# A gated cross-attention block with quantised FFN: all loads ahead of the first transposing transfer, and the bq and bo biases moved off TensorE

## The diff under test

All x, context and weight loads are issued by the sync queue before the first transpose. bo's load moves to the sync queue; the bias rows' loads, their placing, and bq's load move to ScalarE's queue. bq is added by ScalarE while it spreads q (eight activations instead of four). bo, scaled by the gate, is added to the attention's x tiles by one accumulating transfer per batch. The zeroing of `probsT0` is a function of its own, still called right after `zeros`. The written order of the work of all engines is new; sizes and buffers stay as they were.

```diff
     IDLE = 1
+    BLANKS = 5
+
+    IDLE = 0
...
+            def load_bo():
+                sp.dma_start(bo_rows[:, :], bo[None, :].broadcast_to([P, D])).then_inc(bo_in, 16)
...
-            load_ctx(); load_w(0); load_square(wo_sb, Wo, wo_in); load_x(0); load_w(1); load_w(2); load_w(3)
-            load_x(1); load_other_ctx(); load_square(wk_sb, Wk, wk_in); place_biases(); load_x(6); turn_w(0)
-            turn_w(1); load_square(wq_sb, Wq, wq_in); load_x(2); turn_x(0); load_x(7); turn_w(2); turn_w(3); load_x(3)
-            turn_x(1); load_x(4); turn_h(0); load_x(5); turn_h(1); load_x(10); turn_x(2); load_x(8); turn_h(2)
...
+            load_ctx(); load_bo(); load_w(0); load_square(wo_sb, Wo, wo_in); load_x(0); load_w(1); load_x(1)
+            load_other_ctx(); load_w(2); load_x(6); load_square(wk_sb, Wk, wk_in); load_square(wq_sb, Wq, wq_in)
+            load_w(3); load_x(2); load_x(7); load_x(3); load_x(4); load_x(5); load_x(10); load_x(8); load_x(9)
+            load_x(11); turn_w(1); turn_w(0); turn_w(2); turn_x(0); turn_w(3); turn_x(1); turn_h(0); turn_h(1)
...
+            def add_bo(b):
+                pool.wait_ge(gbo_done, 1)
+                pool.wait_ge(rowsn_done, b + 1)
+                pool.dma_start(xin[:, ROWS_TILE[b]:ROWS_TILE[b] + 2, :], gated_bo[:, None, :].broadcast_to([P, 2, D]),
+                               accum_op=ALU.add).then_inc(bo_added[b], 16)
...
-            constants(); load_rows(); split_biases(); add_means(1); rstd_x(0); att_rstd(0); rstd_x(1); add_means(2)
-            att_rstd(1); add_means(3); rstd_x(2); add_means(4); add_means(5); rstd_x(3); rstd_x(4); att_rstd(2)
-            add_means(8); add_means(9); att_rstd(3); rstd_x(5); rstd_x(6); rstd_x(7); rstd_x(8)
+            constants(); split_biases(); add_means(1); rstd_x(0); rstd_x(1); att_rstd(0); att_rstd(1); add_means(2)
+            add_bo(0); add_means(5); add_means(4); att_rstd(2); add_bo(1); add_means(9); add_means(8); att_rstd(3)
+            rstd_x(2); add_means(3); rstd_x(3); add_bo(2); rstd_x(4); add_bo(3); rstd_x(5); rstd_x(6); rstd_x(7)
+            rstd_x(8)
...
-                    last = mm(q_ps[:, c, :], bq_row[:, c * P:(c + 1) * P], ones_f[:, :], start=False, stop=True)
...
-                    mm(wo_ps[:, t, :], ones_f[:, 0:P], bo_rows[0:1, :], start=True, stop=False)
...
+            def load_rows():
+                act.dma_start(fc_rest[:, 0, :], b_fc.rearrange("(q m) -> q m", m=64)).then_inc(bias_in, 16)
+                act.dma_start(proj_rest[:, 0, :], b_proj.rearrange("(q m) -> q m", m=64)).then_inc(bias_in, 16)
+
+            def place_biases():
+                act.wait_ge(blank, IDLE + 1)
+                act.wait_ge(bias_split, 12)
+                for i in range(3):
+                    act.dma_start(bias3[32 * i:32 * i + 1, 0:HID], fc_parts[:, i, :]).then_inc(bias3_in, 16)
+                    act.dma_start(bias3[32 * i:32 * i + 1, HID:HID + D], proj_parts[:, i, :]).then_inc(bias3_in, 16)
...
+            def scale_bq():
+                act.wait_ge(masks_done, 1)
+                act.wait_ge(bkv_in, 48)
+                for c in range(KC):
+                    last = run(bq_mask[:, c, :], query_mask[:, :], ACT.Copy, scale=bq_sb[:, c:c + 1])
+                last.then_inc(bq_done, 1)
...
-                for j in range(4):
-                    last = run(qdiag[:, :, :, j, :], q_ps[:, :, :].rearrange("p c (n r) -> p c n r", r=32), ACT.Copy,
-                               scale=query_mask[:, j:j + 1])
+                for c in range(KC):
+                    for j in range(4):
+                        last = run(qdiag[:, c, :, j, :], q_ps[:, c, :].rearrange("p (n r) -> p n r", r=32), ACT.Identity,
+                                   bias=bq_mask[:, c, j:j + 1], scale=query_mask[:, j:j + 1])
...
             def att_residual(b):
                 rows = xin[:, ROWS_TILE[b]:ROWS_TILE[b] + 2, :]
-                dve.wait_ge(rowsn_done, b + 1)
+                dve.wait_ge(bo_added[b], 16)
```

More of the change, by code:

```diff
@@ L101, in build @@
         idle = sb("idle", [P, 512], BF16)
-        ones_f = sb("ones_f", [1, ROWS])
         wq_sb, wk_sb, wv_sb, wo_sb = (sb(n, [P, KC, D]) for n in ("wq_sb", "wk_sb", "wv_sb", "wo_sb"))
-        bk_sb, bv_sb = (sb(n, [P, KC]) for n in ("bk_sb", "bv_sb"))
-        bq_row = sb("bq_row", [1, D])
+        bk_sb, bv_sb, bq_sb = (sb(n, [P, KC]) for n in ("bk_sb", "bv_sb", "bq_sb"))
+        bq_mask = sb("bq_mask", [P, KC, 4])
         bo_rows, gated_bo = sb("bo_rows", [P, D]), sb("gated_bo", [P, D])
@@ L173, in build @@
         x_in, ctx_rows_in = sems("x_in", len(SEGS)), sems("ctx_rows_in", 2)
-        wk_in, wq_in, wv_in, wo_in, bkv_in, bq_in, bo_in, gates_in, bias_in = (
-            sem(n) for n in ("wk_in", "wq_in", "wv_in", "wo_in", "bkv_in", "bq_in", "bo_in", "gates_in", "bias_in"))
+        wk_in, wq_in, wv_in, wo_in, bkv_in, bo_in, gates_in, bias_in = (
+            sem(n) for n in ("wk_in", "wq_in", "wv_in", "wo_in", "bkv_in", "bo_in", "gates_in", "bias_in"))
         w_in = sems("w_in", 4)
-        x1_in = sems("x1_in", len(SEGS))
+        x1_in, bo_added = sems("x1_in", len(SEGS)), sems("bo_added", B)
         stored = sems("stored", 2)
@@ L186, in build @@
             sem(n) for n in ("ctxT_tr", "ctxT_sb", "mean_mm", "mean_sb", "resm_mm", "res_done"))
-        a_bn_done, a_mv_done, a_ve_done, a_rstd_done, a_shift_done, rowsn_done, rowsT_tr, rowsT_sb = (
-            sem(n) for n in ("a_bn_done", "a_mv_done", "a_ve_done", "a_rstd_done", "a_shift_done", "rowsn_done", "rowsT_tr",
-                             "rowsT_sb"))
+        a_bn_done, a_mv_done, a_ve_done, a_rstd_done, a_shift_done, rowsn_done, bq_done, rowsT_tr, rowsT_sb = (
+            sem(n) for n in ("a_bn_done", "a_mv_done", "a_ve_done", "a_rstd_done", "a_shift_done", "rowsn_done", "bq_done",
+                             "rowsT_tr", "rowsT_sb"))
         k_mm, kT_sb, v_mm, v_sb, q_mm, qT_sb = (sem(n) for n in ("k_mm", "kT_sb", "v_mm", "v_sb", "q_mm", "qT_sb"))
@@ L192, in build @@
             sem(n) for n in ("score_mm", "max_done", "exp_done", "rden_done", "probs_done", "pT_tr", "pT_sb"))
-        att_mm, att_sb, wo_mm, resa_done = (sem(n) for n in ("att_mm", "att_sb", "wo_mm", "resa_done"))
+        att_mm, den_mm, den_inverted, att_divided, att_sb, wo_mm, resa_done = (
+            sem(n) for n in ("att_mm", "den_mm", "den_inverted", "att_divided", "att_sb", "wo_mm", "resa_done"))
         x1_done, mv_done, ve_done, rstd_done, shift_done, xn_done = (
@@ L234, in load_square @@
                 sp.dma_start(a[:, :, :], source.rearrange("(c p) n -> p c n", p=P)).then_inc(arrived, 16)
[L236 to L241, removed]
             def turn_w(u):
@@ L272, in store @@
                 sp.dma_start(out_tiles[b, :, first:first + k, :], result[:, s % 2, t:t + k, :]).then_inc(stored[s % 2], 16)
-            load_ctx(); load_w(0); load_square(wo_sb, Wo, wo_in); load_x(0); load_w(1); load_w(2); load_w(3)
-            load_x(1); load_other_ctx(); load_square(wk_sb, Wk, wk_in); place_biases(); load_x(6); turn_w(0)
-            turn_w(1); load_square(wq_sb, Wq, wq_in); load_x(2); turn_x(0); load_x(7); turn_w(2); turn_w(3); load_x(3)
-            turn_x(1); load_x(4); turn_h(0); load_x(5); turn_h(1); load_x(10); turn_x(2); load_x(8); turn_h(2)
[L278 to L283, removed]
+            load_ctx(); load_bo(); load_w(0); load_square(wo_sb, Wo, wo_in); load_x(0); load_w(1); load_x(1)
+            load_other_ctx(); load_w(2); load_x(6); load_square(wk_sb, Wk, wk_in); load_square(wq_sb, Wq, wq_in)
+            load_w(3); load_x(2); load_x(7); load_x(3); load_x(4); load_x(5); load_x(10); load_x(8); load_x(9)
+            load_x(11); turn_w(1); turn_w(0); turn_w(2); turn_x(0); turn_w(3); turn_x(1); turn_h(0); turn_h(1)
+            turn_h(2); turn_x(2); turn_h(3); turn_h(4); turn_h(5); turn_x(3); turn_h(6); store(0); turn_h(7)
+            turn_h(8); store(1); turn_h(9); turn_x(4); store(2); turn_h(10); turn_h(11); turn_h(12); turn_h(13)
+            turn_h(14); turn_h(15); store(3); turn_x(5); store(4); turn_h(16); turn_h(17); turn_x(6); turn_h(18)
+            turn_h(19); store(5); turn_h(20); turn_h(21); turn_h(22); store(6); store(7); turn_x(7); turn_h(23)
+            turn_h(24); turn_h(25); turn_h(26); turn_x(8); turn_h(27); store(8); turn_h(28); turn_h(29); turn_h(30)
+            store(9); turn_h(31); store(10); store(11)
             for s in (NS - 2, NS - 1):
@@ L305, in constants @@
                                         base=DH - 1, pattern=[[DH, 4]], channel_multiplier=-1).then_inc(const_done, 1)
-                for a, value in ((ones_b, 1.0), (ones_f, 1.0), (minus_half, -0.5), (eps, EPS)):
+                for a, value in ((ones_b, 1.0), (minus_half, -0.5), (eps, EPS)):
                     nc.gpsimd.memset(a[:, :], value).then_inc(filled, 1)
[L308 to L314, removed]
+                pool.wait_ge(filled, 7)
             def split_biases():
@@ L442, in project_q @@
```

(136 more changed lines are left out.)

57 lines of the change are left out of this document (removed).

## The program it belongs to

```python
# x: 4 x 1024 x 256, ctx: 4 x 154 x 256, all float32; 16 heads of depth 16
n = layernorm(x)
qh, kh, vh = heads(n @ Wq + bq), heads(ctx @ Wk + bk), heads(ctx @ Wv + bv)
logits = qh @ kh.T * 0.25
b = (i >= j - 154 + 1024)            # query i, key j
p = softmax(logits * b - 1e10 * (1 - b))
x = x + tanh(g_xattn) * ((p @ vh) @ Wo + bo)
# block_quant: blocks of 32 along K share the exponent of their largest value, 3 mantissa bits
n = layernorm(x)
h = gelu(block_quant(n) @ block_quant(w_fc).T + b_fc)         # 256 -> 1024
x = x + tanh(g_ffn) * (block_quant(h) @ block_quant(w_proj).T + b_proj)
```

## Where the time went without the edit

| | before |
|---|---|
| median of 3 runs (lowest to highest) | 223.76 us (223.33 to 226.68) |
| the profiled execution's time | 225.06 us |
| its span | 223.3 us |
| VectorE (DVE) busy | 196.4 us, 88% |
| TensorE (PE) busy | 177.8 us, 80% |
| ScalarE (ACT) busy | 128.8 us, 58% |
| GpSimd (POOL) busy | 35.9 us, 16% |
| VectorE busy in 0 to 40 us | 27.84 us |
| mean granted TensorE clock | 0.881 |

### Profiler output for the unedited kernel

One profiled execution on the slowest core, in us unless ns is written; L12 is line 12 of the kernel. 1 busy time (PEld: TensorE's weight loads), 2 busy tenths in 40 slices (PEclk: granted clock), 3 DMA queues, 4 the chain that ended last, 5 costly groups with the idle time before them and its releaser, 6 DMA issues.

```text
span 223.3 us, 3826 instructions
## 1 busy us (share of the span) xinstructions
PE 177.8 (80%) x1269; PEld 112.0 (50%) x1269; DVE 196.4 (88%) x447; ACT 128.8 (58%) x367; POOL 35.9 (16%) x65
## 2 busy tenths in 40 slices
PE   7544659987298999769999983999997899909743
PEld 2222457544164755546675562565666455505522
DVE  7459696899988999999998999995599999899981
ACT  2201355779999645669836969763398953511200
POOL 7073114243037000202004100000200000300000
PEclk9885556999679999958999999699999999976978
DMA  4994946986861955752330454270042455226673
GB/s 107 253 359 106 226 146 119 188 167 141 143 156 48 155 118 141 115 124 48 109 81 1 93 143 95 48 189 3 0 98 47 94 144 141 47 47 164 144 165 118
DMA packets 62223, 26.99 MB, mean 121 GB/s; under 512 B 48243, under 2 KB 61915, under 8 KB 62203
## 3 DMA queue, kind: packets, MB, share of 16 engines
q1 hardware_dynamic: 58026, 23.45, 43.5%
q0 software_dynamic: 3072, 3.02, 8.8%
q10 hardware_dynamic: 1104, 0.27, 0.5%
HBM read 8.11 MB, written 4.19 MB: 55 GB/s over the span
## 4 chain that ended last, share of the span: by engine, by line
DVE 34%; PE 28%; issue 12%; ACT 9%; DMA 7%; POOL 7%; SPq 2%; DVEq 0%; POOLq 0%; ACTq 0%
DVE h_amax L898 6%; PE fc_ps L526 5%; DVE hqi L916 5%; ACT probs L645 4%; DVE hq L925 4%; DMA proj_rest<-in_L_ffn_b_proj 4%; PE fc_ps L524 3%; PE upper L507 3%; DMA xin<-in_x 2%; DVE neg_max L804 2%; DVE probs L822 2%; DVE xqi L884 2%; POOL rstd L344 2%; PE y_ps L543 2%; PE lower L443 2%
## 5 line engine op out<-in xcount | busy, mean ns | idle before, releaser
L679 ACT ACTIVATE h<-fc_ps 128x512 f32<-128x512 f32 x64 | 38.2, 633 | 27.5 <-PE fc_ps L526 27.2
L543 PE MATMUL y_ps<-wprojT,hqT 128*128 128x256 bf16 x256 | 38.1, 299 | 7.7 <-DMA hqT<-hq 7.7
L916 DVE TENSOR_TENSOR hqi<-h,h_inv 128x1024 int16<-128x1024 f32 x32 | 39.1, 1222 | 0.0
L526 PE MATMUL fc_ps<-wfcT,xqT 128*128 128x512 bf16 x128 | 39.1, 386 | 0.0
L898 DVE TENSOR_REDUCE h_amax<-h 128x32 f32<-128x1024 f32 x32 | 39.0, 1218 | 0.0
L543 PEld LDWEIGHTS y_ps<-wprojT,hqT 128*128 128x128 bf16 x256 | 26.7, 106 | 15.5 <-DMA hqT<-hq 9.8
L524 PE MATMUL fc_ps<-bias,ones_b 96*128 96x512 bf16 x64 | 25.2, 393 | 3.2 <-ACT h L679 3.1
L925 DVE TENSOR_TENSOR hq<-hqi,h_pow 128x1024 bf16<-128x1024 int16 x32 | 22.1, 689 | 0.0
L342 POOL TENSOR_TENSOR ve<-mv,eps 128x4 f32<-128x4 f32 (+1 forms) x9 | 5.5, 611 | 101.6 <-DVE mv L846 101.6
L669 ACT ACTIVATE xn<-xin,shift,rstd 128x256 f32<-128x256 f32 x32 | 16.9, 609 | 5.3 <-DVE shift L852 5.3
L526 PEld LDWEIGHTS fc_ps<-wfcT,xqT 128*128 128x128 bf16 x128 | 12.8, 100 | 12.5 <-issue 1.1
(11 more groups left out here) (137 smaller groups left out, 340.2 us busy)
## 6 DMA issues: line engine op xcount, KB each, us to landing
xin<-in_x SPq DMA_DIRECT2D x8, 256.0 KB, 4.0
xin<-in_x SPq DMA_DIRECT2D x4, 512.0 KB, 4.8
xin<-res_mean POOLq DMA_DIRECT2D x4, 512.0 KB, 6.4
out<-result SPq DMA_DIRECT2D x8, 256.0 KB, 2.4
out<-result SPq DMA_DIRECT2D x4, 512.0 KB, 3.2
wfc_raw<-in_L_ffn_w_fc SPq DMA_DIRECT2D x2, 512.0 KB, 9.4
wproj_raw<-in_L_ffn_w_proj SPq DMA_DIRECT2D x2, 512.0 KB, 11.7
xin<-res_mean POOLq DMA_DIRECT2D x3, 256.0 KB, 4.5
```

Of the source, the lines that this page charges most:

```text
L526: last = mm(fc_ps[i][:, :], xqT[:, s % 2, KC * t + c, :], wfcT[:, 4 * i:4 * i + 4, c, :], start=False, stop=(c == KC - 1))
L543: last = mm(y, hqT[:, n % TBUF, c, :], wprojT[:, c, :], start=False, stop=(c == HC - 1))
L679: run(h[:, n % HBUF, i * HALF:(i + 1) * HALF].rearrange("p (n w k) -> p n k w", w=BLK, k=PAIR), fc_ps[i][:, :].rearrange("p (n k w) -> p n ...
L916: tt(pairs(hqi[:, n % 2, :]), pairs(h[:, n % HBUF, :]), over_block(h_inv[:, n % HBUF, :]), ALU.mult)\
```

## Measured

Change in run time: +5.1%.

The changed kernel takes 235.69 us (median of 4 runs, 235.25 to 237.25) against 223.82 us before: a ratio of 1.051, with a 95% interval of 1.046 to 1.056. It is slower, and outside the range forecast. Every ratio is taken between the undisturbed executions of a run and of the kernel before on the same chip, and the profile of the run with bo back on TensorE, the only one of a disturbed execution, is read as a hint only.

The account below looks back on a forecast made before the run. VectorE, busy 196.4 of 223.3 us, was taken to bound the kernel. Minus 3 us at the start, minus 2 us in the attention and 1 us from freed queue slots sum to minus 6 us: 217.8 us, range 212.5 to 223.5.

Parts of the forecast that it names:

- the sum: Whole kernel: gains from VectorE's 27 us of idleness, at the start, in the attention and mid-kernel, total minus 6 us.
- the accumulating bo transfer should be done long before its reader: In the attention: the new transfer that adds bo was expected to land well before its result is needed; no size given.
- Gain at the start: Start of kernel: VectorE's waits for bo rows (2.9 us) and first attention rows (2.1 us) shrink to about 2 us together: minus 3 us.
- Gain in the attention: Attention: bq and bo products leave TensorE, some 2.5 us per batch; counts only at the residual's 3.5 us wait: minus 2 us.
- ScalarE's price: Attention: eight half-size spreads of q replace four of 529 ns on ScalarE, estimated at 0.7 us more.
- Another 1 us from free queue slots in the middle: Mid-kernel: queue slots freed where x loads stood between the transposes may give another 1 us.
- The slow case named: Weight transposes queue behind about 3 MB more x loads; first fc product 8 us late, 229 us; slower by over 2%: 0.12.

## Afterwards

### Why the prediction was wrong

**The main cause.** The change is slower because the new order of GpSimd's queue sends eight accumulating transfers (2816 KB: five of 256 KB and three of 512 KB) in a burst at 36 to 50 us, and the transpose of x's slot 1, which TensorE needs next, shares the DMA engines with them. That transpose took 14.6 us instead of 3.2 us; TensorE stood still for 13.2 us, up to 60.8 us, and VectorE, which needs TensorE's next result, for 10.7 us, up to 64.4 us, and 10.7 us is nearly all of the 11 us by which the span grew. With the burst broken up, and the order of all other engines left as it was, the ratio to the kernel before fell from 1.051 to 1.021 (1.016 to 1.027); with two more transfers kept away from a second transpose, to 1.0045 (0.9995 to 1.0095). The longest transpose of x went from 14.6 to 6.3 to 3.3 us in these steps. Issuing the transpose 5.8 us earlier into the same burst left it at 14.2 us.

**The step that failed** is in the sum: it counts what the waits of the kernel before can give back, and puts nothing against it for GpSimd's queue. Of the new transfers of that queue the forecast said only that "the accumulating bo transfer should be done long before its reader". That was true of the reader, since VectorE never waits for it, and beside the point: the forecast asked who reads the transfer, not what the transfer runs beside. The new order of GpSimd's work, which stands in the diff, was taken as neutral. It was not: in the kernel before, the variances between the transfers, whose inputs GpSimd waits for (5.1 and 2.8 us in this stretch), left three transfers from 36 to 50 us; the new order has eight, from 35.7 to 49.2 us.

The early loads are not the cause by themselves. In the kernel before, GpSimd also waited 23.7 us for late x loads, of which 21.0 us kept two later transfers apart, at 54.0 and 89.4 us. With the loads early and the old order of GpSimd kept, these waits shrank to 1.4 us and the ratio was 0.9999 (0.996 to 1.004); the new order with the late loads was not tried. Nor is it the added bo transfers alone: with bo back on TensorE, and six transfers left in the burst, the ratio stayed at 1.053 and the longest transpose of x still took 9.6 us. Why the 5 us by which it was shorter gained nothing there is open.

The Trainium skill, page "DMA: Bandwidth & Descriptors", section "Queues, rings and completion order", says that each DMA engine takes turns between the queues that have work for it, packet by packet. The trace agrees that the queues share the engines: from 46 to 61 us packets of GpSimd's queue were under way for 85.6% of the engines' time and those of the sync queue for 40.6%, together more than the whole. No run here shows in what order the turns were given. That the two kinds of transfer compete for the engines' time is read from these shares; no run separates it from other things that they share.

**Gain at the start, forecast at 3 us: the sum was right, its parts less so.** VectorE's idle time in the first 40 us is 12.2 us before and 9.1 us after. The waits for the bo rows (2.9 us) and the first attention rows (2.1 us), which were to shrink to 2 us together, are gone; a wait of 2.5 us for x tiles with their means added (`bn` after `res_mean`) is new.

**Gain in the attention, forecast at 2 us from products taken off TensorE: the mechanism was there.** The waits at the attention residual (3.5 us before) are gone after the change. ScalarE's price was mis-sized: the spreading of q, in eight half-sized operations instead of four, was put at 0.7 us more for each batch. The kernel after has on its page

```profile
L653 ACT ACTIVATE qdiag<-lower,bq_mask,query_mask 128x160 f32<-128x160 f32 x32 | 12.4, 485 | 1.7 <-PE lower L441 1.7
```

Eight halves of 485 ns, which now also add a bias, replace four of 529 ns: each takes only 8% less, and the busy time rose from 7.1 to 12.4 us, 1.3 us a batch.

**Another 1 us from free queue slots in the middle: not seen.** The early loads, run alone in the kernel before, gave a ratio of 0.9999.

**The slow case named, early loads that delay the weight transposes and with them the first fc product by 8 us, was the wrong one.** The second of the transposes of w_fc did land later, at 33.9 us instead of 27.8 us, but the first fc product starts at 36.1 us after the change and at 39.5 us before, so the loads did not hold it up. VectorE did stand idle for longer than the 8 us that were named, but at 53.7 us and because of another queue. The slower time does not bear this case out.

**Where the gain went once the transfers are spread.** The kernel with the accumulating transfers spread out in both steps has the early gain and no wait at the attention residual, and is still no faster. VectorE's idle time, worked out from its busy time by stretch:

| stretch, us | before | after | after, transfers spread |
|---|---|---|---|
| 0 to 40 | 12.2 | 9.1 | 9.2 |
| 40 to 70 | 1.6 | 13.5 | 2.5 |
| 70 to 130 | 1.4 | 1.6 | 4.5 |
| 130 to 190 | 5.0 | 2.6 | 3.3 |
| 190 to the end | 6.7 | 10.9 | 8.8 |
| sum | 26.9 | 37.7 | 28.3 |

With the transfers spread it gains 3.0 us up to 40 us and 1.7 us from 130 to 190 us. It gives back 4.0 us from 40 to 130 us, where it waits for variances (3.5 us in three waits), for scores (1.8 us) and for the product of the mean's residual (1.4 us of a longer wait), and 2.1 us at the end, where the last output waits 4.4 us for its product instead of 3.0 us. These waits may go with the new written order of all engines. No run put the old order back with the rest of the change, so that the order is their cause is argued, not shown.

### What to carry to other kernels

A transfer's price is not only its own landing: list what else will be in flight, and keep accumulating transfers away from the moment at which a transpose is on the path. Before the order of a queue is changed, ask what the old one kept apart; here the variances between the accumulating transfers spaced them out, at no cost. A long transpose costs only where someone waits for it: with the early loads alone one took 6.6 us, VectorE had other work, and the ratio was 0.9999. When such a kernel slows down, compare the median and the longest time to landing of the transfers on the path: 3.1 and 14.6 us pointed to one transfer among nine.

### What the runs showed of the hardware

Accumulating transfers are slow in a crowd. Issued one at a time in the kernel before, those of 512 KB landed in a median of 6.4 us; in the burst of the changed kernel it was 10.8 us. There GpSimd's queue moved 1.79 MB in the 15 us from 46 to 61 us, 119 GB/s, with packets under way for 85.6% of the engines' time; from 25 to 30 us, when the sync queue's loads made up nearly all traffic, the queues together moved 357 GB/s.

TensorE paid again after the wait. It had been idle for 13.2 us, and the granted clock, 1.00 in the stretch from 40 to 50 us, was 0.59 in that from 50 to 60 us; 0.50 of full speed is the lower of its two levels, 1.2 GHz. A pair of fc products took 0.85 us at first, and 0.43 us from 66 us on.
